# Causal polynomial attention: diagonal key blocks spread among the whole ones

**Profile.** How to read it: one execution, slowest core, us unless ns; L and a number is a source line. 1 busy time by engine, 2 the same in 40 slices (tenths; PEclk the granted TensorE clock), 3 DMA queues, 4 the chain that set the end, 5 groups by cost and what they waited for, 6 DMA issues and landing times. The chain is left out here.

```text
span 2780.3 us, 59063 instructions
## 1 busy us (share of the span) xinstructions
PE 2738.6 (98%) x24080; PEld 1307.8 (47%) x24080; DVE 2079.6 (75%) x2208; ACT 1689.2 (61%) x2207; POOL 508.6 (18%) x430
## 2 busy tenths in 40 slices
PE   8999999999999999999999989999999999999999
PEld 6888733333333333333333335455545554555554
DVE  5777789999999989999999997655555555555555
ACT  5677688898898999899999964221222222222222
POOL 4888701121112111212012211000000000000000
PEclk9999999999999999999999999999999999999999
DMA  5444548878688868888578763010101010101000
GB/s 172 133 109 112 144 119 191 199 167 172 148 195 190 187 134 191 189 186 182 137 161 193 150 160 121 31 46 1 46 1 46 1 46 1 46 1 46 1 16 16
DMA packets 221106, 304.94 MB, mean 110 GB/s; under 512 B 96560, under 2 KB 145712, under 8 KB 219312
## 3 DMA queue, kind: packets, MB, share of 16 engines
q0 software_dynamic: 42624, 155.21, 26.7%
q1 hardware_dynamic: 178224, 146.09, 18.8%
HBM read 111.97 MB, written 42.20 MB: 55 GB/s over the span
## 5 line engine op out<-in xcount | busy, mean ns | idle before, releaser
L1104 ACT ACTIVATE work<-pair_ps 128x1024 f32<-128x1024 f32 (+3 forms) x1152 | 1035.0, 966 | 77.0 <-PE pair_ps L984 70.9
L1331 DVE TENSOR_TENSOR powers<-work 128x2048 f32<-128x2048 f32 x404 | 905.5, 2283 | 70.6 <-ACT work L1104 61.9
L984 PE MATMUL pair_ps<-first_q,shared 128*32 128x512 f16 (+3 forms) x9216 | 634.7, 363 | 9.7 <-DVE ones L1187 4.1
L1004 PE MATMUL pair_ps<-powers,shared 128*32 128x512 f32 (+3 forms) x4608 | 554.3, 558 | 1.0 <-ACT work L1104 0.7
L984 PEld LDWEIGHTS pair_ps<-first_q,shared 128*32 128x32 f16 x9216 | 237.4, 97 | 611.8 <-issue 430.4
L1023 PE MATMUL pair_ps<-powers,ones 128*32 128x512 f32 (+3 forms) x3488 | 409.6, 546 | 0.0
L1676 ACT ACTIVATE shared<-ring,unscale 128x512 f32<-128x512 f32 x128 | 87.9, 687 | 508.4 <-PE ring L1582 508.4
L1596 PE MATMUL y_ps<-w_down,kept 128*128 128x512 f16 x1488 | 326.2, 379 | 0.0
L1174 POOL DMA_DIRECT2D power_sum<-powers x232 | 199.6, 895 | 670.6 <-DVE powers L1331 306.5
L1753 DVE SCALAR_TENSOR_TENSOR work<-ring,unscale,shared 128x512 f32<-128x512 f32 x128 | 95.9, 749 | 287.9 <-ACT shared L1676 283.7
L1596 PEld LDWEIGHTS y_ps<-w_down,kept 128*128 128x128 f16 x1488 | 145.5, 98 | 176.1 <-issue 4.0
(11 more groups left out here) (201 smaller groups left out, 3491.2 us busy)
## 6 DMA issues: line engine op xcount, KB each, us to landing
power_sum<-powers POOLq DMA_DIRECT2D x280, 512.0 KB, 5.6
shared<-qk_scr SPq DMA_DIRECT2D x128, 128.0 KB, 5.1
first_q<-qk_scr SPq DMA_DIRECT2D x128, 128.0 KB, 3.7
x_in<-in_x SPq DMA_DIRECT2D x32, 256.0 KB, 2.9
v_scr<-v_out SPq DMA_DIRECT2D x32, 256.0 KB, 2.5
qk_scr<-qk_round SPq DMA_DIRECT2D x32, 256.0 KB, 2.4
qk_scr<-qk_rest SPq DMA_DIRECT2D x32, 256.0 KB, 2.5
shared<-v_scr SPq DMA_DIRECT2D x32, 256.0 KB, 6.0
```

What stands on the lines that cost most here:

```text
L984: mm = pe.matmul(score_pair[g, u][r * D:(r + 1) * D, h, n0:], k_stack[i // BPC][:, hh, m0:m0 + D], q_stack[j % QBUF][:, hh, n0:], start=Tr ...
L1004: mm = pe.matmul(sums_pair[g, j][hh * D:(hh + 1) * D, 0, n0:], v_grp[:, i, hh * D:(hh + 1) * D], both(powers, st, POWBUF)[:, hh, n0:], sta ...
L1104: act.activation(half(squares, u, SQBUF)[:, :, n0:], score_pair[g, u][:, :, n0:], ACT.Square).then_inc(squares_ready, 1)
L1331: dve.tensor_tensor(pw[:, :, :], sq[:, :, :], sq[:, :, :], ALU.mult).then_inc(dve_powers, 1)
```

**Old kernel.**

- median of three runs: 2782.63 us
- profiled execution: its own time, its span: 2782.03 us, 2780.3 us
- busy TensorE, VectorE, ScalarE, GpSimd: 98%, 75%, 61%, 18% of the span
- 420 to 1800 us (1380 us): TensorE, VectorE, ScalarE busy: 1361.97, 1257.54, 1165.66 us
- granted TensorE clock there: 1.00

**Task.**

```
h = layernorm(x) * (1 + ca) + sa          # x: 4096 x 512
q, k, v = split(h @ w_qkv)                # 16 heads of 32; rope, layernorm on q and k
a = einsum("bhnd,bhmd->bhnm", q, k) ** 4  # no softmax: the fourth power
a = tril(a)                               # causal
att = (a / a.sum(-1)) @ v
x = x + ga * (att @ w_out)
h = layernorm(x) * (1 + cb) + sb
x = x + gb * (sparse_2_of_4(silu(h @ w_gate) * (h @ w_up)) @ w_down)
```

**Change tried.** Chunk j now takes, in every j + 1 blocks, j whole ones and then one on the diagonal, so that its last block is still the last diagonal one. For chunks 3 to 7 the chunk's last whole block no longer goes to the DMA sum; of those only block 19 of chunk 5 did.

```
-        steps = [(j, i) for j in range(NCH) for i in range(BPC * (j + 1))]
+        def key_blocks(j):
+
+            whole, cut = iter(range(BPC * j)), iter(range(BPC * j, BPC * (j + 1)))
+            return [next(cut if at % (j + 1) == j else whole) for at in range(BPC * (j + 1))]
+
+        steps = [(j, i) for j in range(NCH) for i in key_blocks(j)]
...
         by_dma = [st for st in range(S) if st not in diagonals and
-                  (steps[st][1] % 3 == 1 if steps[st][0] >= 3 else steps[st][0] == 2 and steps[st][1] % 4 == 2)]
+                  (steps[st][1] % 3 == 1 and steps[st][1] < BPC * steps[st][0] - 1 if steps[st][0] >= 3 else steps[st][0] == 2 and steps[st][1] % 4 == 2)]
```

**Estimate beforehand.** TensorE was taken to bound the attention. To 2782.6 us before, the prediction added 3.4 us for chunk 5's denominators and about 3 to 4 us of waiting at twelve chunk ends, giving 2789 us, range 2779 to 2806.

**After the run.** New time over old: 1.0203, so slower.

The changed kernel takes 2840.64 us (2837.78 to 2847.32, four runs) against 2783.06 us before on the same chip: a ratio of 1.0203, 95% interval 1.0191 to 1.0214, 57.6 us slower. The profiled execution took 2842.67 us with a span of 2840.9 us.

A forecast was written before the change was run, and what follows sets the result against it.

The forecast's parts named there:

- the twelve chunk ends that were named: Ends of chunks 2, 3 and 6: TensorE waits 0 to 1 us each for the DMA sum, some 4 us.
- TensorE sets the pace and streams nearly without a hole: Attention: a whole block costs TensorE 2.58 us, or 1.72 with denominators by DMA; reordering finds almost no hole to close.
- counter-case: Attention: additions land in time, alternation evens out ScalarE's bursts and wins back slightly more than the denominators cost; 2780 us.
- Four more denominators in chunk 5 cost 3.4 us: Chunk 5: block 19 loses its DMA sum, so four groups each pay 0.86 us on TensorE, 3.4 us in all.
- The slack until the sum is taken in falls to 7.7 us in chunks 2, 3 and 6: Chunk ends: time from last summed block's powers to TensorE's need, 16.1 us before; three diagonals (5.8 us) now precede that block.
- The additions need about 7 to 10 us and wait 0 to 1 us: Ends of chunks 2, 3 and 6: DMA additions nearly fit 7.7 us of slack; some 4 us of waiting on the path.
- less crowded: DMA additions at chunk ends: thought more spread out now, so about 7 to 10 us needed where about 11.1 were used.
- 10.3 us of slack: Ends of chunks 4 and 7: time left from the last summed block's powers until TensorE needs the DMA sum.
- ScalarE's corners behind VectorE's backlog are covered by the score slots: Diagonals: ScalarE's corner squares may wait for VectorE's backlog, but score slots should cover most of it; no size given.

**Why the prediction was wrong.**

The prediction was 2789 us with a range of 2779 to 2806, slower by little; the kernel took 2840.6 us. The direction was right, and most of the loss came at the twelve chunk ends that were named, but the size was missed by a factor of nine: 57.6 us against 6.

The main cause: the change lets the sum that DMA adds up land after TensorE wants it, at the ends of chunks 2, 3 and 6 in nearly every one of the four groups (eleven of twelve ends by more than 1.6 us) and once, for 7.7 us, at the very last end. TensorE waited 42.6 us in 15 places for it (before: 1.3 us in 2), and behind seven of those waits it ran at half the clock. With the new order kept and other blocks summed, so that the last addition stands four to six steps ahead of the end, the kernel took 2794.9 us against 2785.0 before: 48 of 58 us were gone. With the old order kept and only the last addition of those three chunks issued three steps later, it took 2825.1 us: 40 us slower without any reordering.

- **TensorE sets the pace and streams nearly without a hole, so reordering has almost nothing to win.** Right in the main. Before, at the end of chunk 6 in group 2, each piece on TensorE starts as soon as the one ahead has run, through the diagonals too. But chunk 5 did have holes there: in groups 0 to 2 its scores among the diagonals started 1.1 us late in all (one of these waits, 0.22 us for ScalarE's squares, is in view at 547.09 us), and in group 3 they did not. The alternating order closed them, 3.3 us in three groups, as the prediction's counter-case had it, in which the alternation evens out ScalarE's bursts; chunk 5 is the only chunk that became shorter, by 1.0 us.
- **Four more denominators in chunk 5 cost 3.4 us.** They are there: 32 more records of that line (3,520 against 3,488), two for each of the 16 matmuls. In the total of chunk 5 they do not show, since that chunk lost its holes (3.3 us) and its late sum (1.1 us) with them: its four lengths are 53.84 us each, where they were 54.1, 54.2, 55.0 and 53.0. The one without a loss, 53.0, grew by the 0.86 us of its four denominators.
- **The slack until the sum is taken in falls to 7.7 us in chunks 2, 3 and 6.** Nearly right, by two errors that cancel. The rows that it was worked out from were of chunk 6 and not of chunk 7, and the block summed last there was 22, the last whole one but one, and not the last but two; its slack before was 13.9 us and not 16.1. Less the 5.8 us of the three diagonals that now stand ahead of it, that is 8.1 us, and 7.6 to 8.3 us were measured.
- **The additions need about 7 to 10 us and wait 0 to 1 us.** This is the step that failed. From the powers to the landing of the second half 10.7 us passed in the mean of those twelve ends of chunks 2, 3 and 6 (before the change 9.4), and 8.1 us were left: TensorE waited 2.7 us an end in the mean (32 us at the twelve) and not 0.3. The prediction's own 7 to 10 us against 7.7 already allow up to 2.3 us an end, and it had read 11.1 us as used, which it lowered for additions that are "less crowded", without a row for that.

  With more room the additions did not land sooner. GpSimd now issues both halves within 1 us at nine of the twelve ends (before at four), and then they take longer: at the end of chunk 6 in group 2 the halves were issued at 1239.35 and 1241.94 before and landed 6.3 and 6.2 us after the start of their issue; now, at 1279.27 and 1280.10, they took 7.4 and 9.5 us. Over the whole trace before, the second half landed in 7.6 us in the median where it was issued within 1 us of the first, and in 6.3 us where it was not (after: 8.0 and 6.7 us). The Trainium skill, page "DMA: Bandwidth & Descriptors", section "Issuing engines are not separate DMA queues", says that transfers run on the same 16 DMA engines and interleave there, whichever engine started them; these landing times agree. In chunk 2 the halves were issued together before as well, and the need still rose there, from 9.1 to 10.5 us in the mean; why stays open.
- **What the prediction did not have: the clock.** After 7 of the 15 waits the granted clock falls from 2.4 to 1.2 GHz. In six of them the stretch from the taking in of the sum to the next whole block's denominators takes 4.4 to 4.8 us instead of 2.85, 10.0 us in all; with some 1.1 us at the last end it is about 11 us. With TensorE kept busy by matmuls of zero weights in place of most of the wait, the clock stayed at 2.4 GHz at all twelve ends of chunks 2, 3 and 6. The Trainium skill, page "TensorE: Matmul & The Clock Gate", Part 1, has the array at 1.2 GHz when it has been idle and at 2.4 GHz when it is busy; the records here agree, they show these two levels, and the lower one behind waits, though not behind each.
- **The last chunk of all.** The prediction left 10.3 us of slack there and no wait. This chunk grew by 10.5 of the 59.8 us: its wait is 7.7 us and its clock about 1.1. The last addition (1686.0 and 1687.4 us) is issued behind the first of four loads of weights for the next phase, 512 KB each (from 1683.8 us), and its halves land in 9.7 and 12.1 us. Before the change they were issued ahead of these loads (1630.8 and 1633.3, the loads from 1634.4 us) and landed in 5.2 and 6.7 us. With the sum early the first half went ahead of the loads and landed in 5.0 us, and the second, issued just behind the first load, in 9.8 us. That the loads slow it is argued from these traces; no run took them away.
- **ScalarE's corners behind VectorE's backlog are covered by the score slots.** Right in the main: ScalarE waited 26.0 us for masks, less than the 39.7 us before, and the scores waited 5.7 us for ScalarE's squares instead of 3.0. With the sum early, where TensorE stands still less, they waited 10.7 us.

The sum: 41.3 us more of waits for the DMA sum (42.6 less the 1.3 of before), about 11 us of clock and 3.4 us of denominators make some 56 of the 59.8 us by which the attention grew, and 3.3 us of closed holes stand against them. Some 7 us are left that were not told apart; TensorE's other waits in view grew from 4.3 to 8.9 us. With the sum early, 4.7 us stayed unexplained, and the order itself may cost them.

Two rows show the last chunk's crowding, from the issues between 1684 and 1700 us of the changed kernel (KB each, median us to landing), and one from the end of the same chunk a group earlier:

```profile
powers<-in_w_up SPq DMA_DIRECT2D x2, 512.0 KB, 14.5
power_sum<-powers POOLq DMA_DIRECT2D x2, 512.0 KB, 10.9
```

```profile
power_sum<-powers POOLq DMA_DIRECT2D x2, 512.0 KB, 5.8
```

**What to carry to other kernels.**

When work is reordered, look for what is handed over at the end of the loop: a side job in DMA that had its landing time hidden behind the last short steps loses that cover when whole steps come last. Choosing other blocks for it, so that it ends earlier, won most of the loss back here (2794.9 against 2840.6 us), though the old order stayed the fastest at 2785.0 us. Measure a transfer's need from the moment its data is ready to its landing, for the way it will be issued, and not from a median of issues that took turns. Where TensorE streams without a hole, count a wait of some 3 us as more than itself: here the slow clock behind six waits of 2.06 to 4.86 us added 1.5 to 2.0 us to each.

**What the runs showed of the hardware.**

A wait of about 2 to 5 us can cost TensorE half its clock for some us afterwards, but not each one does: the two waits of 3.06 us at ends of chunk 6 were both followed by a stretch at 1.2 GHz, while one of 3.67 us at the first end of chunk 2 was not. What TensorE waits for makes no difference that these traces show: a wait of 3.03 us for ScalarE had such a stretch behind it too. Matmuls of zero weights kept the clock at 2.4 GHz as real ones do, for 2.58 us at twelve ends. And two accumulating transfers of 512 KB issued within a microsecond landed 7.4 and 9.5 us after the start of their issue, where taking turns they had taken 6.3 and 6.2.
